# Token turns and down products ahead of a position's first score items, and ScalarE's copies in that order

**Profiler page.** How to read it: one execution, slowest core, us unless ns; L and a number is a source line. 1 busy time by engine, 2 the same in 40 slices (tenths; PEclk the granted TensorE clock), 3 DMA queues, 4 the chain that set the end, 5 groups by cost and what they waited for, 6 DMA issues and landing times. The chain is left out here.

```text
span 2401.3 us, 34271 instructions
## 1 busy us (share of the span) xinstructions
PE 2026.7 (84%) x10096; PEld 1133.4 (47%) x10112; DVE 1603.6 (67%) x3213; ACT 1356.7 (56%) x2419; POOL 1093.2 (46%) x964
## 2 busy tenths in 40 slices
PE   4587887798989888998989888898889998897980
PEld 3123242455455545555455545555455545455660
DVE  5547585747667786768767686758767686646542
ACT  1465656566766666666666656666666666651110
POOL 1011125200436556273726466273736456737676
PEclk8598988899999999999999999999999999999995
DMA  2747506152544637272644537271544537334664
GB/s 90 181 95 243 99 23 143 58 132 69 146 143 118 157 96 197 76 185 73 167 130 138 142 93 196 75 195 63 159 138 120 147 93 200 102 107 141 188 170 96
DMA packets 229406, 311.23 MB, mean 130 GB/s; under 512 B 28513, under 2 KB 205025, under 8 KB 222321
## 3 DMA queue, kind: packets, MB, share of 16 engines
q1 hardware_dynamic: 143728, 183.18, 28.7%
q0 software_dynamic: 33280, 75.53, 11.7%
q10 hardware_dynamic: 52224, 50.34, 6.5%
HBM read 169.95 MB, written 138.48 MB: 128 GB/s over the span
## 5 line engine op out<-in xcount | busy, mean ns | idle before, releaser
L836 ACT ACTIVATE pt<-S 128x512 f32<-128x512 f32 x1024 | 548.3, 602 | 88.4 <-PE S L1125 75.5
L823 ACT ACTIVATE pt<-S 128x1024 bf16<-128x1024 f32 x384 | 386.0, 1027 | 122.7 <-PE S L1101 111.2
L1101 PE MATMUL S<-ks,qs 96*128 96x512 bf16 x1024 | 316.9, 415 | 126.1 <-DVE mx L1366 56.9
L1125 PE MATMUL S<-qs,ks 98*128 98x512 bf16 x1024 | 325.2, 392 | 38.1 <-ACT pt L836 24.5
L978 PE MATMUL GU<-w_s,hT 128*128 x1376 | 344.8, 395 | 11.7 <-ACT hT L790 7.9
L618 POOL TENSOR_TENSOR pt<-pt,parts 128x512 f32<-128x512 f32 x32 | 42.0, 1312 | 629.4 <-ACT parts L859 629.4
L647 POOL DMA_INDIRECT hs<-rows,idx x256 | 260.1, 1016 | 140.0 <-issue 74.8
L1381 DVE TENSOR_TENSOR pt<-pt 128x2048 bf16<-128x2048 bf16 (+3 forms) x384 | 306.4, 798 | 9.3
L1317 DVE SCALAR_TENSOR_TENSOR ff<-ff,GU 128x256 f32<-128x256 f32 x234 | 97.7, 418 | 294.0 <-ACT ff L783 293.1
L978 PEld LDWEIGHTS GU<-w_s,hT 128*128 128x128 f32 x1376 | 265.0, 197 | 59.3 <-issue 21.7
L1137 PE MATMUL S<-pt,v_s 128*32 128x512 f32 x2048 | 282.9, 624 | 0.0
(11 more groups left out here) (190 smaller groups left out, 3184.3 us busy)
## 6 DMA issues: line engine op xcount, KB each, us to landing
hin<-hs SPq DMA_DIRECT2D x192, 256.0 KB
ys<-yst ACTq DMA_DIRECT2D x192, 256.0 KB
part_rows<-parts SPq DMA_DIRECT2D x64, 384.0 KB, 2.6
qs<-part_rows SPq DMA_DIRECT2D x192, 128.0 KB
ks<-part_rows SPq DMA_DIRECT2D x192, 128.0 KB
hs<-yst SPq DMA_DIRECT2D x8, 1536.0 KB, 13.5
xl<-x SPq DMA_DIRECT2D x16, 512.0 KB, 4.1
xa<-x SPq DMA_DIRECT2D x16, 512.0 KB, 3.9
```

Source lines behind the costliest of these rows:

```text
L823: act.activation(tiles_b[e % 2][:, 2 * j:2 * j + 2, :], S4[:, lo:lo + 2, :], ACT.Copy).then_inc(s_ra, 1)
L836: act.activation(pt[:, g % 2, j, :], S[s % 3], ACT.Exp, scale=SM_SCALE).then_inc(s_ex, 1)
L1101: mm = pe.matmul(banks[j], qs[0:ROWS, h, q * P:(q + 1) * P], ks[0:ROWS, h, :], start=True, stop=True)
L1125: pe.matmul(S[s % 3], ks[0:ROWS + SHIFT_ROWS, h, kt * P:(kt + 1) * P], qs[0:ROWS + SHIFT_ROWS, h, :], start=True, stop=True).then_inc(s_st, 1)
```

**Old kernel.**

- time, median of 3 runs: 2412.97 us (2412.55 to 2420.02)
- the profiled execution's own time: 2403.25 us
- its span: 2401.3 us
- mean granted clock of TensorE: 0.932
- TensorE busy: 2026.7 us, 84%
- VectorE busy: 1603.6 us, 67%
- ScalarE busy: 1356.7 us, 56%
- GpSimd busy: 1093.2 us, 46%
- TensorE idle before the maxima's scores (L1101), released by ScalarE's copies: 159.9 us, 238 times
- the same, released by VectorE's maxima: 141.6 us, 111 times

**Reference program.**

```python
h = _layernorm(x, axis=-1) * (1 + ca) + sa
x = x + ga * _L0_attn_ref(h, ...)      # 16 heads of 16, softmax over 512 keys
h = _layernorm(x, axis=-1) * (1 + cb) + sb
x = x + gb * _L0_ffn_ref(h, ...)
...
# _L0_attn_ref
attn = jnp.einsum('bhnd,bhmd->bhnm', q, k) * scale
attn = jax.nn.softmax(attn, axis=-1)
out = jnp.einsum('bhnm,bhmd->bhnd', attn, v)
...
# _L0_ffn_ref: 16 experts of 128 hidden, 4 per token, and a shared expert of 256
g = jnp.einsum('nh,ehm->enm', x, w_gate)
u = jnp.einsum('nh,ehm->enm', x, w_up)
inter = jax.nn.silu(g) * u
y_e = jnp.einsum('enm,emh->enh', inter, w_down)
y = jnp.einsum('ne,enh->nh', combine, y_e)
shared = jnp.dot(jax.nn.silu(jnp.dot(x, sw_gate)) * jnp.dot(x, sw_up), sw_down)
```

**Modification.** In positions 0 to 5 TensorE issues a position's first two score items behind the router's logits, the token turns for the next step and the down product of the step before, instead of ahead of them. ScalarE copies the first item behind the token and result evictions instead of ahead of them. VectorE's list is not changed. In position 5 neither a token turn nor a down product stands.

```diff
@@ scalar, iteration
                     if 1 <= b <= NB and e == logits_at:
                         logits_copy(b - 1)
-                    if folds:
-                        copy_pair(b, e, 0)
                     for g in gs[0:1]:
                         exp_group(b, g)
                     if b >= NB and inner:
@@
                     if result is not None and not on_vector(b, e):
                         result_out(result)
                     if folds:
+                        copy_pair(b, e, 0)
                         copy_pair(b, e, 1)
@@ tensor, iteration
                     if b >= NB and inner:
                         turn_inner(*inner)
-                    for k in items[0:2]:
-                        max_item(b, k)
                     for g in gs[0:1]:
                         scores_times_v(b, g)
@@
                         turn_tokens(following)
                     if done:
                         down(*position_before(b, e))
+                    for k in items[0:2]:
+                        max_item(b, k)
                     if e in ROWS_SLOT and attends:
                         turn_maxima(b, ROWS_SLOT.index(e))
```

**Estimate beforehand.** Waits for score banks handed between engines, not TensorE's rate, set positions 0 to 4. 2.6 us over 12 iterations is 31 us, 27 taken: 2440 us predicted, range 2414 to 2462, chance of slower 0.74.

**Outcome.** Slower: a run takes 1.6% more time than it did.

The changed kernel takes 2454.45 us (median of 4 runs, 2444.42 to 2461.53), the kernel before 2414.76 us: a ratio of 1.0159, 95% interval 1.0126 to 1.0193, so 38 us slower (30 to 47). No work was added: both pages count 34271 instructions. The two profiled executions lie further apart than the medians: the one before, 2403.25 us, is the fastest execution of that kernel anywhere in these runs, the one after the slowest of its four. What the two traces differ by, 58 us of span, overstates the 38 us by half.

What follows compares the result with a forecast made beforehand.

Steps and rivals of the forecast that it cites:

- its sum of 31 us: Positions 0 to 4 together 2.6 us longer, over the 12 iterations with token turns there; 27 us of it was taken.
- Position 0, forecast 1.0 us: VectorE's first maximum gets its scores late and starts 1.0 us later; statistics, second maximum and all behind follow.
- The wait that the forecast read there, 2.01 us: Position 0: TensorE already idled 2.01 us for the last scores, which VectorE's second maximum releases.
- Position 1, forecast nothing: A 3.3 us row normalization on VectorE stands in front of the maximum and hides the move: 0.
- Positions 3 and 4, forecast 0.7 and 0.2: Position 3: ScalarE's second copy starts 0.7 us later; position 4: 0.2 us.
- The reason given for them: ScalarE's first copy stands behind the result; the second item's scores need its bank, so ScalarE idles some 0.6 us between copies.
- Position 2, forecast 0.7 in every iteration: As in position 3, ScalarE's second copy starts 0.7 us later, counted in all 12 iterations.
- The rival that the forecast named: TensorE bridges bank waits and is spared the slow stretch behind position 1's wait: about 2400 us; chance of faster 0.15.

**Why the prediction held, and where its steps did not.**

**The main cause.** A position is one of the 16 steps of an iteration. The new order does its token turns and down products first, so its first scores start 1.3 us later, and the engines that read them, VectorE in position 0 and ScalarE in positions 3 and 4, have nothing else to do meanwhile; in position 2 of every second iteration the scores now stand behind a wait of about 4 us for a transfer. With the order changed on TensorE alone the kernel took 2452.33 us against 2420.01 (ratio 1.0121), most of the whole change's 1.0159. Two places carry nearly two thirds of it: position 0, and position 2 of the odd iterations. With the old order put back in both, the ratio fell to 1.0058 (1.0030 to 1.0085), so about 24 of 38 us are theirs.

**Direction and size.** 2440 us was forecast, slower by 27; measured were 2454.45 us and 38 more than before. The direction and its reason, banks handed over later in a chain that nothing behind makes up for, held. Of the 11 us that it fell short, about 7 stand with position 2 (the remainder of 15 us below, where the sum had 8), and 4 are what the forecast took off its sum of 31 us for waits that would absorb some, without a row that showed them.

**Position 0, forecast 1.0 us: right.** VectorE's first maximum used to start right behind the gating; now it idles 0.88 us for its scores, and the layernorm statistics and second maximum follow. The second maximum starts 7.16 us into the position instead of 6.2, and the shortest position 0 went from 7.91 to 8.88 us. With the old order put back in position 0 alone the kernel took 2439.64 us, 1.0077 of the one before. The wait that the forecast read there, 2.01 us, was that of an unusual iteration: a statistics step took 0.98 us in it instead of 0.17, and the usual wait was 1.19 us. The size came from the first maximum's start, so the slip did no harm.

**Position 1, forecast nothing: right.** With the new order there alone the kernel took 2419.96 us against 2418.02, ratio 1.0003 (0.9986 to 1.0020). The row normalization on VectorE covers it: behind it the first maximum found its scores ready in eleven of twelve iterations of the changed kernel. It did so although the forecast's 3.3 us for the normalization were again not the usual: in ten of twelve iterations before it took less than 1.8 us. The trace of the changed kernel shows the position 0.9 us longer all the same. A mean by position from one profiled execution mixes in the clock, and it was the run of that position by itself that told.

**Positions 3 and 4, forecast 0.7 and 0.2: right in size** (6.37 to 7.11 us and 8.42 to 8.61). They remain when the two large places are put back: 0.9 us in 12 iterations is 11 of the 14 us still measured then.

**The reason given for them was half wrong.** It laid the loss to the first copy standing behind the result eviction. With ScalarE's old order and TensorE's new one, position 3 took 7.06 us, against 7.11 with both; ScalarE only waits ahead of the first copy (0.68 us) instead of ahead of the second (0.70). It is the late scores, in either order. The result eviction does matter when the down product comes late: the other half alone, ScalarE's order with TensorE's old one, is the worst of all, 2474.98 us, because the copy then waits for a result whose down product stands behind the scores.

**Position 2, forecast 0.7 in every iteration: the step that failed.** The forecast read one even iteration and used it for all twelve. In the even ones the mean position grew by 0.1 us (7.26 to 7.36); the shortest did grow, from 6.11 to 6.96 us, but most of the others had spent that time before already. In the odd ones it grew by 1.8 us (12.59 to 14.40). There the token turn waits for a transfer, 3.8 us of idle TensorE before and 4.3 after in iteration 5, and the kernel before used the time ahead of it for four scores, their copy, a maximum and a fold. The change put the waiting instruction at the head of the list, and all that stands behind it on that engine waits too: in iteration 5 the first maximum's scores reach VectorE after 7.52 us of idle time, where before it had no wait. Then comes the clock: in iteration 5 of the changed kernel TensorE runs at 1.2 GHz (granted clock 0.50) after that idle time, and the scores that used to be done at full clock ahead of the wait take 1.91 us instead of 1.03 behind it. From the token turn to the next gate/up product the mean went from 5.47 to 8.40 us, with 3.9 us more at half clock; the four scores' 1.03 us at full clock, which moved into this stretch, leave 1.9 of the 2.9 us for the clock, as an estimate. The Trainium skill, page "TensorE: Matmul & The Clock Gate", section "What's actually happening", says that TensorE's clock is throttled by default and that activity releases it. The half clock behind the idle time fits that; a release did not come in iteration 5 while TensorE was busy for 8.34 of 8.61 us. By the Trainium skill's rule on the same page, section "Terms" (the penalty is the time at the lower clock, times one minus the share of the clock that is passed), an estimate for those 3.9 us would be 1.9 of the 2.9 us. With the old order put back in this position of the odd iterations alone, it took 11.97 us and the kernel 2437.47 us (ratio 1.0077), so about 20 of the 38 us were gone.

**The odd iterations' wait does not swallow position 0's delay.** It might have, as the data come at a time of their own. But the chain to them starts in position 0 as well: layernorm statistics, then GpSimd's power and its scatters, then the load. From the power's start to the token turn it took 16.5 us before and 16.3 after on the mean of the six odd iterations, and the power started 6.4 us into position 0 before and 7.3 us into it after. So what comes ahead of that power is paid nearly in full, and what comes behind it in positions 0 and 1 is hidden in the odd iterations. With ScalarE's order alone changed, the power started at 6.4 us as before, positions 0 and 1 of the odd iterations took 1.9 us more, and the token turn still came no later (22.4 us behind position 0's start, 22.9 before).

**The rival that the forecast named**, less time at half clock and a kernel at about 2400 us, went the other way: in the profiled executions the time at half clock grew from 329 to 398 us. Most of that is the choice of the two executions. Worked out from the granted clock and the span of every run (twice the missing share of the clock, times the span), the kernel before had 363 us at half clock on the mean of 11 runs and the changed one 381 us on the mean of its four (granted clocks 0.919 to 0.927). Time at half clock was not the cause by itself: with the new order in position 1 alone the profiled execution had 365 us of it, and the kernel's time was that of the one before; with the old order in position 0 and in the odd iterations' position 2 it was about the same, 364 us, with a ratio of 1.0058; and with ScalarE's order alone changed the runs had 369 us of it on the mean and were 55 us slower than the kernel before.

**What stays open.** No run separates clock and order. An estimate bounds the clock's part: work at half clock takes at most twice as long (the four scores 1.91 us against 1.03), so the 18 us more of it (363 to 381) cost at most 9 of the 38 us. With the old order put back in the odd iterations' position 2 the runs' mean is 362 us, that of the kernel before, so this excess goes with that position; the single runs scatter by more than it. The order's shifts add up to 12 us for position 0 and 11 for positions 3 and 4; the remaining 15 are left, by subtraction, to the odd iterations' position 2, where both act together. Putting back position 0 or the odd position 2 alone gained some 20 us each, but both together 24; how much of that is overlap and how much chance is open.

**What to carry to other kernels.**

Read at least one full period of the pipeline before multiplying a wait by the number of iterations: here every second iteration has a transfer wait that the others lack, and it made one of the two largest losses. Check too that the row is a usual one: the position read here had a step of 0.98 us that took 0.17 us elsewhere. An instruction that may wait for a transfer belongs behind the independent work that other engines are waiting for; ahead of it, it costs that work its cover, and here the work then ran at half clock too. When two engines' lists are reordered together, try each half alone: it shows which order makes the loss, and that a half may be worse than the whole (here 1.0227 against 1.0159). Compare the clocks of all runs before reading a clock change out of one pair of traces.

**What the runs showed of the hardware.**

After 4.28 us of idle time in iteration 5 of the changed kernel, TensorE was busy for 8.34 of the next 8.61 us, and the granted clock stayed at 0.50 through the whole of it. Before the change, after 3.81 us of idle time, it averaged 0.70 over a stretch of 4.96 us. With the old order put back in that place, after 3.50 us of idle time, the whole position had a granted clock of 1.00:

```profile
689.59:699.42 9.83, 6.24 (x34) 4.16 (x33) 6.73 (x12) 5.63 (x9) 1.72 (x2) 1.00 0.45 141
```

So idle times less than a microsecond apart ended with very different clocks. That last case is the exception among its six odd iterations, which spent 4.55 us of the position at half clock on the mean (5.69 before, 9.42 in the changed kernel). One place in one profiled execution does not price the clock, and a whole kernel scatters as well: the one before ran between 2406.94 and 2428.84 us in 23 runs.
